# Layer-1 attention: cross rounds first, part of the queries', probabilities' and context's work on other engines

## The chip, the cores and the metric

The kernel runs on the eight cores of one Trainium2 chip. Each core does one of the eight sequences, and no core talks to another. The metric is device time in microseconds (us) of the slowest core. The engines are named as in the profile: PE (TensorE, matrix products), DVE (VectorE), ACT (ScalarE), POOL (GpSimd) and SP, whose queue sends the DMAs.

## The reference, cut to what matters

Four layers, each an attention to the context and a feed-forward part. The change touches the attention of layer 1 (`L1_xattn`), on 128 tokens of width 256:

```
ln_out = _ln(hidden_states, ln_w, ln_b)                  # 128 x 256
q  = _ln(_fp8_linear_pertensor(ln_out, wq,  ...))        # 16 heads of 128, per-head norm
k  = _ln(_fp8_linear_pertensor(ln_out, wk,  ...))        #  8 heads of 128
v  =     _fp8_linear_pertensor(ln_out, wv,  ...)
core = _gqa(q, k, v)                                     # softmax(q k / sqrt(128)) v, own keys
qx = _ln(_fp8_linear_pertensor(ln_out, wqx, ...))
kx, vx = split(cond @ w_kv_x);  kx = _ln(kx)             # keys and values of the context
xout = _gqa(qx, kx, vx)
catq = _div_clamp_fp8(concat(core, xout), proj_smooth)   # rounded to fp8
out  = (catq @ wproj) * scales
```

`_fp8_linear_pertensor` rounds its input to fp8 first, with a scale for each of q, qx, k and v. The keys and values of the context (`kx`, `vx`) depend on `cond` alone, not on the tokens.

## The kernel before

The layers follow one another as stages A to H; stage C is the attention of layer 1. Each engine runs a program of its own, in order, and waits on counting semaphores ("flags"). An engine that waits holds up all that is behind it in its program.

Stage C works in eight **rounds** of four heads. Rounds 0 to 3 are the own keys, 4 to 7 the context. Every second round "brings" four heads of keys and values, which serve two rounds. A round goes through these steps:

- PE: project the queries (`project_q`; two passes of 128x512), in rounds that bring them also keys and values (`project_k`, `project_v`, and `turn_k`); transpose the normalised queries (`turn_q`), `scores`, transpose the probabilities (`turn_p`), `weigh` (probabilities by values), `out_` (output projection, L854).
- DVE: per-head variances (`head_variances`, L722 to L727), normalise queries and keys (`head_normed`, L734), the largest score (`largest`, L1000), the inverse of the sum (L1004), and `rounded`: scale, clamp and the first part of rounding the context to fp8 (L1011, L1013, then `fp8_shift`, L740 to L742).
- POOL: the power -1/2 of the variance (`head_power`, L730), the product of probabilities and inverse sums (`probabilities`, L943), and `unshifted`, the last subtraction of the rounding (L950).
- ACT: `exps` (L907), and the copies out of PSUM `v_out`, `k_T`, `q_T` (L899), `p_T` (L915).

`C_slots` writes the rounds as a software pipeline: in slot n each engine goes through a fixed list of (lag, step) and does the step of round n - lag. The queries are projected in slot n, `scores` come with lag 2, `turn_p` with 3, `weigh` with 4, `rounded` with 5, `out_` with 6.

Ahead of the rounds, the tokens are normalised (`norm_stats` on DVE, `norm_power` on POOL, `normed` on DVE), transposed by PE, copied by ACT (`xT`, L873) and rounded to fp8 by `scaled_input` on DVE, ten small instructions for each of q, qx, k and v. The programs also hold, between these, steps of stage E that prepare its keys early (`E_project`, `E_key_steps`, `E_keys_whole`, `E_scaled_keys`, `E_rest_of_high`, `E_low`, `E_turn_keys`, `E_keys_T`). Stage C begins when DVE adds stage B's result to X (L228), and ends with the same line.

SP sends the weights in a fixed order. The query weights of the context (`C_qx`) go into space that stages A and B use, and are sent after B's end; the weights of layer 1's feed-forward part (`D_attention`, `D_ffn`) after round 6's values are projected.

Of the kernel before, what the change touches and what calls it, by code (L numbers as in the profile page):

```python
# [28 lines left out]
P = 128  # L29
NB = 8  # L30
D = 256
# [54 lines left out]
def program(nc, t, out):  # L86
    with ExitStack() as ctx:
# [385 lines left out]
        HQ_B = (4, 0)  # L473
# [31 lines left out]
        def B_tensor(pe):  # L505
# [30 lines left out]
            E_turn_keys(pe, 1)  # L536
            for n in range(2):
# [42 lines left out]
        def B_gpsimd(pool, ch):  # L580
            norm_power(pool, ch, LB, sixteenth=True)
            E_rest_of_high(pool, 0)
            E_low(pool, 0)
            E_scaled_keys(pool, 1)
            E_rest_of_high(pool, 1)
            E_low(pool, 1)
            E_scaled_keys(pool, 2)
            E_rest_of_high(pool, 2)

        def B_vector(dve, ch):  # L590
# [57 lines left out]
            C_prepare(dve, ch)  # L648
            dve.wait_ge(B_down.sem, B_down.at())
# [7 lines left out]
        for name, a, w, g in (("q", KC, 2048, "C_q"), ("k", KC, 1024, "C_k"), ("v", KC, 1024, "C_v"), ("kx", KC, 1024, "C_cross"),  # L657
                              ("vx", KC, 1024, "C_cross"), ("qx", KC, 2048, "C_qx"), ("proj", 32, D, "C_proj")):
# [14 lines left out]
        C_rstd = sb("C_rstd", [P, 3, 4])  # L673
        C_top = sb("C_top", [P, 2, 4])
# [23 lines left out]
        C_o, C_oread, C_shifted, C_cats = flag("C_o_E_pv", 8), flag("C_oread", 8), flag("C_shifted", 8), flag("C_cats_E_max", 8)  # L698
# [19 lines left out]

        def head_variances(ch, n, bank, square_):
# [12 lines left out]
        def head_normed(n, bank, dst):  # L732
            for h in range(4):
                last = nc.vector.tensor_scalar(dst[:, h, :], PS[:, bank, h * P:(h + 1) * P], C_moments[:, n, h, 0:1], C_rstd[:, n, h:h + 1],  # L734
                                               ALU.subtract, ALU.mult)
            return last

        def fp8_shift(ch, y, m, t):
# [3 lines left out]
            return nc.vector.tensor_tensor(t, y, m, ALU.add)  # L742

# [9 lines left out]
        cross = lambda u: u // 4  # L753
        quad = lambda u: (u // 2) % 2
        brings_kv = lambda u: u % 2 == 0
        pair = lambda u: u // 2

        def C_tensor(pe):
            turn_x(pe, LC, KV_BANK)
            E_project(pe, 3, (1,))  # L760
            E_turn_keys(pe, 2)
            keep_clock(S_BANK, 3)

            def project(bank, xs, w, c0):
                rows_ = lambda k: ctxT[:, 0, k, :] if xs == CONTEXT else C_xs[:, xs, k * P:(k + 1) * P]
                return matmuls(PS[:, bank, :], [(rows_(k), w[:, k, c0:c0 + 512]) for k in range(KC)])

            def project_k(u):
                if brings_kv(u):
                    if u == 0:  # L770
                        loaded(pe, "C_k")
                        pe.wait_ge(C_scaled.sem, C_scaled.at(0))
                    else:
                        pe.wait_ge(C_vdone.sem, C_vdone.at(pair(u) - 1))
                    if u == 4:
                        loaded(pe, "C_cross")
                    project(KV_BANK, CONTEXT if cross(u) else 2, wC["kx" if cross(u) else "k"], 512 * quad(u)).then_inc(C_k.sem, 1)

            def project_q(u):
                if u == 0:  # L780
                    loaded(pe, "C_q")
                    pe.wait_ge(C_scaled.sem, C_scaled.at(1))
                if u == 4:
                    loaded(pe, "C_qx")
# [3 lines left out]
                project(Q_BANK[u % 2], cross(u), wC["qx" if cross(u) else "q"], 1024 * quad(u) + 512 * (u % 2)).then_inc(C_q.sem, 1)  # L788

            def project_v(u):  # L790
                if brings_kv(u):
                    if u == 0:
                        loaded(pe, "C_v")
                        pe.wait_ge(C_scaled.sem, C_scaled.at(2))
                    pe.wait_ge(C_kns.sem, C_kns.at(pair(u)))
# [1302 lines left out]
```

## Time and profile before

| | |
|---|---|
| runs | 298.58 us median of 3 (298.1, 298.58, 316.1) |
| profiled execution | 300.48 us; its slowest core, core 6, spans 298.7 us |
| all cores of it | spans of 290.6 to 298.7 us |
| busy share of core 6's span | PE 76%, DVE 65%, ACT 43%, POOL 30% |
| stage C on core 6 | from 65.78 us to 158.49 us |
| chain that ended last | PE 35%, DVE 31%, issue 11%, ACT 9%, POOL 6%, DMA 5% |

Times in the rows are us from the start of core 6's span. A line of the timeline gives start, duration, engine, source line, operation, output <- inputs with partitions x elements and type, and the count of instructions merged in it; a bracket gives idle time ahead of it and who ended it. PE counts an fp32 product as two instructions. PEclk is the granted TensorE clock as a share of its full 2.4 GHz.

### The profile page before, as it was taken

Reading aid. Unit: us, or ns where it says so; the run is one execution under the profiler, and the core shown is the slowest. Engines: PE = TensorE matmul, PEld = TensorE weight load, DVE = VectorE, ACT = ScalarE, POOL = GpSimd, SP = SyncE. Lnnn points to the kernel's source line nnn. Section 1 sums busy time; section 2 is a strip of 40 time slices with the busy share of each in tenths; the row PEclk is TensorE's granted clock in tenths of the full one; section 3 lists DMA queues with packets and bytes.
Section 4 is the critical chain, followed back from the end, with each engine's and each line's share of the span. In section 5 each row is a group of like instructions: output and inputs, shape, how many; then the busy total and the mean of one; then the engine's idle time right before and its main releaser. Section 6 shows DMA issues by size and latency. Waiting matters only on the chain.

```text
span 298.7 us, 4101 instructions; the slowest of 8 cores (290.6 to 298.7 us)
## 1 busy us (share of the span) xinstructions
PE 227.5 (76%) x1448; PEld 167.6 (56%) x1448; DVE 194.4 (65%) x503; ACT 128.8 (43%) x281; POOL 90.5 (30%) x115
## 2 busy tenths in 40 slices
PE   1588767756848999997888998296677755995696
PEld 1476535644414666666767887283244344674595
DVE  4539579976897899997576390816789861545012
ACT  2116874572307455254303194012688972423330
POOL 4051215114411544445242651197132210100000
PEclk9869797959968999997999899759659795896578
DMA  5999960008004910059904890000000000000000
GB/s 132 351 317 357 298 231 0 0 0 292 4 1 140 360 64 0 1 190 295 311 7 152 302 327 19 0 0 3 0 0 2 0 2 0 1 2 0 0 0 18
DMA packets 7669, 31.22 MB, mean 105 GB/s; under 512 B 1993, under 2 KB 3666, under 8 KB 5346
## 3 DMA queue, kind: packets, MB, share of 16 engines
q1 hardware_dynamic: 7650, 30.98, 31.1%
q8 instruction: 11, 0.18, 0.3%
q14 instruction: 8, 0.07, 0.1%
HBM read 30.84 MB, written 0.13 MB: 104 GB/s over the span
## 4 chain that ended last, share of the span: by engine, by line
PE 35%; DVE 31%; issue 11%; ACT 9%; POOL 6%; DMA 5%; SPq 1%; POOLq 0%; ACTq 0%; DVEq 0%
PE PS L241 13%; PE PS L1331 4%; DVE small L1596 3%; DVE front L734 3%; DMA E_kv<-in_E_kv 3%; DMA back<-in_H_row 2%; PE PS L1164 2%; DVE C_stats L722 2%; POOL small L1569 2%; POOL C_cross_kv L1812 2%; SPq L1910 1%; PE PS L1864 1%; DVE front L1603 1%; DVE front L1013 1%; DVE front L742 1%
## 5 line engine op out<-in xcount | busy, mean ns | idle before, releaser
L241 PE MATMUL PS<-back,front 128*128 128x512 f32 (+1 forms) x52 | 26.4, 642 | 6.2 <-DVE front L972 5.0
L1331 PE MATMUL PS<-E_kv,ctxT 128*128 128x256 f32 x64 | 20.9, 485 | 4.7 <-DMA E_kv<-in_E_kv 3.1
L1549 ACT ACTIVATE front<-PS,small 128x1024 f32<-128x1024 f32 x16 | 19.3, 1208 | 6.0 <-POOL small L1569 6.0
L907 ACT ACTIVATE front<-PS,C_top 128x128 f32<-128x128 f32 x32 | 11.3, 365 | 21.8 <-DVE C_top L1000 21.8
L1331 PEld LDWEIGHTS PS<-E_kv,ctxT 128*128 128x128 f32 x64 | 15.8, 256 | 8.4 <-issue 5.3
L1596 DVE TENSOR_REDUCE small<-PS 128x1 f32<-128x1024 f32 x16 | 19.4, 1217 | 1.1 <-PE PS L1504 1.0
L730 POOL TENSOR_TENSOR C_rstd<-C_rstd,minus_half 128x4 f32<-128x4 f32 x12 | 12.1, 1010 | 26.3 <-DVE C_rstd L727 26.3
L241 PEld LDWEIGHTS PS<-back,front 128*128 128x128 f32 x52 | 10.2, 211 | 17.5 <-issue 14.8
L241 PE MATMUL PS<-front,back 128*128 128x128 f32 (+1 forms) x104 | 15.6, 315 | 2.6 <-DVE front L503 1.6
L734 DVE TENSOR_SCALAR front<-PS,C_moments,C_rstd 128x128 f32<-128x128 f32 x48 | 16.1, 403 | 2.2 <-POOL C_rstd L730 2.2
L1569 POOL TENSOR_SCALAR small<-small,ln 128x1 f32<-128x1 f32 x16 | 8.8, 553 | 26.0 <-DVE small L1596 26.0
L241 PEld LDWEIGHTS PS<-front,back 128*128 128x128 f32 (+1 forms) x104 | 13.8, 215 | 4.0 <-DVE front L503 2.1
L854 PE MATMUL PS<-back,front 128*128 128x256 f32 x64 | 15.3, 382 | 0.9 <-POOL front L950 0.8
L241 PEld LDWEIGHTS PS<-E_vq,front 128*128 128x128 bf16 x128 | 4.4, 99 | 19.3 <-ACT front L1543 16.6
L1504 PE MATMUL PS<-E_kT,front 128*128 128x512 bf16 x32 | 12.8, 505 | 2.8 <-ACT front L1549 1.6
L1603 DVE TENSOR_SCALAR front<-front 128x1024 bf16<-128x1024 f32 x16 | 11.1, 693 | 5.1 <-ACT front L1549 5.0
L241 PE MATMUL PS<-E_vq,front 128*128 128x16 bf16 x128 | 5.9, 173 | 10.5 <-ACT front L1543 10.4
L854 PEld LDWEIGHTS PS<-back,front 128*128 128x128 f32 x64 | 11.6, 190 | 3.0 <-POOL front L950 1.7
L1513 PE MATMUL PS<-ident_b,front 128*128 128x128 bf16 x128 | 12.8, 260 | 0.0
L943 POOL TENSOR_TENSOR front<-front,C_sum 128x512 f32<-128x512 f32 x8 | 8.3, 1041 | 12.4 <-DVE C_sum L1004 12.4
L722 DVE BATCH_NORM_STATS2 C_stats<-PS 128x6 f32<-128x128 f32 x48 | 10.6, 283 | 2.2 <-PE PS L241 1.7
L225 ACT COPY xT<-PS 128x256 f32<-128x256 f32 x5 | 1.9, 373 | 23.4 <-PE PS L220 23.4
(360 smaller groups left out, 576.4 us busy)
## 6 DMA issues: line engine op xcount, KB each, us to landing
back<-in_C_proj SPq DMA_DIRECT2D x1, 4096.0 KB, 13.5
back<-in_C_q SPq DMA_DIRECT2D x1, 2048.0 KB, 23.4
back<-in_C_qx SPq DMA_DIRECT2D x1, 2048.0 KB, 7.5
back<-in_F_w SPq DMA_DIRECT2D x2, 1024.0 KB
front<-in_B_gate SPq DMA_DIRECT2D x1, 1024.0 KB, 11.3
front<-in_B_up SPq DMA_DIRECT2D x1, 1024.0 KB, 13.4
front<-in_B_down SPq DMA_DIRECT2D x1, 1024.0 KB, 15.4
back<-in_C_k SPq DMA_DIRECT2D x1, 1024.0 KB, 16.2
```

The source lines that it names most:

```text
L241: last = nc.tensor.matmul(dst, a, b, start=n == 0, stop=n == len(pairs) - 1)
L722: ch.mark(nc.vector.bn_stats(C_stats[:, n, h, :], PS[:, bank, h * P:(h + 1) * P]))
L730: return nc.gpsimd.tensor_tensor(C_rstd[:, n, :], C_rstd[:, n, :], minus_half[:, 0:4], ALU.pow)
L734: last = nc.vector.tensor_scalar(dst[:, h, :], PS[:, bank, h * P:(h + 1) * P], C_moments[:, n, h, 0:1], C_rstd[:, n, h:h + 1], ALU.subtrac ...
L854: last = nc.tensor.matmul(PS[:, OUT_BANK, 0:D], C_[u % 2]["cat"][:, h, :], wC["proj"][:, 4 * u + h, :], start=u == 0 and h == 0, stop=u == ...
L1331: nc.tensor.matmul(PS[:, bank, b * D:(b + 1) * D], ctxT[:, 2 * r + b, k, :], wE_kv[:, k, half * D:(half + 1) * D], start=k == 0 and b == 0 ...
L1504: last = nc.tensor.matmul(PS[:, E_SCORES[u % 3] + n, :], E_qT[:, u % 2, u // 2, :], E_kT[:, u // 2, n * 512:(n + 1) * 512], start=True, st ...
L1513: last = nc.tensor.transpose(PS[:, E_PT, :].bitcast(BF16)[:, b * P:(b + 1) * P], E_pb[:, u % 2, b * P:(b + 1) * P], ident_b[:])
L1549: nc.scalar.activation(E_e[:, u % 2], two(E_SCORES[u % 3]), ACT.Exp, scale=small[:, u:u + 1], bias=small[:, 48 + u:49 + u], accum_out=smal ...
L1569: nc.gpsimd.tensor_scalar(small[:, 48 + u:49 + u], small[:, 80 + u:81 + u], small[:, 32 + u:33 + u], ln_255[:], ALU.mult, ALU.add).then_in ...
L1596: nc.vector.tensor_reduce(small[:, 80 + u:81 + u], two(E_SCORES[u % 3]), AX.X, ALU.max).then_inc(E_top.sem, 1)
L1603: nc.vector.tensor_scalar(E_pb[:, u % 2], E_e[:, u % 2], MAGIC, MAGIC - 1.0, ALU.add, ALU.subtract).then_inc(E_pbs.sem, 1)
```

## The change

- **Order.** Rounds 0 to 3 are now the context, 4 to 7 the own keys. The output weights and smoothing columns follow (`block_of`).
- **Context keys and values early.** The first four heads of `kx` are projected in stage B (`C_cross_keys(pe, 0)`), with their variances (DVE, ahead of the addition to X) and power (POOL). Normalising, transposing and copying them, and the values, happen while the tokens of stage C are being normalised; the second four heads come right after the first query projection. Rounds 2 and 4 bring own keys, round 1 the context's second heads; rounds 5 to 7 bring none.
- **Queries normalised by ACT**: four ACTIVATEs with scale and bias. POOL makes the bias from mean and power, so `power_q` has three instructions instead of one.
- **Probabilities scaled by ACT**: four ACTIVATEs with a scale, first in each slot of ACT's list. POOL's `probabilities` goes.
- **Rounding of the context finished by DVE**: POOL's `unshifted` goes, and `rounded` ends with the subtraction.
- **Around them.** DVE normalises X before `E_key_steps`; `E_keys_whole` comes after the first `scaled_input`; POOL's `E_low(2)` waits for the normalised tokens; three filler products (`keep_clock`) go; SP sends `C_q` where it sent `C_qx`, and `D_attention` after the fourth query projection.

```diff
             E_turn_keys(pe, 1)
+            C_cross_keys(pe, 0)
...
             E_rest_of_high(pool, 2)
+            C_power_k(pool, 0)
...
             C_prepare(dve, ch)
+            C_variances_k(dve, ch, 0)
...
-            C_slots([(0, project_k), (0, project_q), (1, project_v), (1, turn_k), (2, scores), (4, weigh), (3, turn_p), (6, out_), (1, turn_q),
+            project_q(0)
+            E_turn_keys(pe, 2)
+            C_cross_keys(pe, 1)
+            C_cross_values(pe, 1)
+            C_slots([(0, project_k), (0, next_q), (1, project_v), (1, turn_k), (2, scores), (4, weigh), (3, turn_p), (6, out_), (1, turn_q),
...
+            def normed_q(u):
+                act.wait_ge(C_qrstd.sem, C_qrstd.at(u))
+                if u >= 2:
+                    act.wait_ge(C_qturned.sem, C_qturned.at(u - 2))
+                for h in range(4):
+                    last = nc.scalar.activation(C_[u % 2]["qn"][:, h, :], PS[:, Q_BANK[u % 2], h * P:(h + 1) * P], ACT.Identity,
+                                                scale=C_rstd[:, 1 + u % 2, h:h + 1], bias=C_offset[:, u % 2, h:h + 1])
+                last.then_inc(C_qns.sem, 1)
...
+            def probabilities(u):
+                p = C_[u % 2]["p"]
+                act.wait_ge(C_recip.sem, C_recip.at(u))
+                for h in range(4):
+                    last = nc.scalar.activation(p[:, h, :], p[:, h, :], ACT.Copy, scale=C_sum[:, u % 2, h:h + 1])
+                last.then_inc(C_ps.sem, 1)
...
-            C_slots([(1, v_out), (1, k_T), (2, exps), (3, p_T), (1, q_T), (0, last_keys)])
+            C_slots([(3, probabilities), (1, v_out), (1, k_T), (2, exps), (0, normed_q), (3, p_T), (1, q_T), (0, last_keys)])
...
+                n = 1 + u % 2
+                offset = C_offset[:, u % 2, :]
+                ch.mark(nc.gpsimd.tensor_scalar(offset, C_moments[:, n, :, 0], -1.0, None, ALU.mult))
+                ch.link(head_power(n))
+                nc.gpsimd.tensor_tensor(offset, offset, C_rstd[:, n, :], ALU.mult).then_inc(C_qrstd.sem, 1)
...
-                fp8_shift(ch, c["y"], c["m"], c["t"]).then_inc(C_shifted.sem, 1)
+                ch.link(fp8_shift(ch, c["y"], c["m"], c["t"]))
+                if u >= 2:
+                    dve.wait_ge(C_outs.sem, C_outs.at(u - 2))
+                nc.vector.tensor_tensor(c["cat"], c["t"], c["m"], ALU.subtract).then_inc(C_cats.sem, 1)
...
-            C_slots([(3, inverse_sums), (5, rounded), (0, variances_k), (0, variances_q), (2, largest), (0, normed_k), (0, inputs), (0, normed_q), (0, cross_inputs)])
+            C_slots([(3, inverse_sums), (5, rounded), (0, variances_k), (0, inputs), (0, variances_q), (2, largest), (0, normed_k), (0, last_input)])
```

## Rows read from the trace of the kernel before

**Rows 1.** Stretches: length; busy us (count) of PE, PEld, DVE, ACT, POOL; PEclk; DMA.

```profile
100.70:134.20 33.50, 33.06 (x160) 22.51 (x160) 30.35 (x117) 16.17 (x54) 14.77 (x15) 1.00 0.26 88
...
134.20:142.00 7.80, 5.81 (x26) 5.09 (x27) 5.86 (x15) 3.92 (x16) 4.09 (x4) 0.78 0.98 296
```

**Rows 2.** Instructions of PE, in order of time: start, us; the wait ahead in brackets.

```profile
61.68 1.03 PE L540 MATMUL PS<-ident_b,back 128*128 128x128 bf16 x8 [3.85 <-DVE back L609]
...
79.13 3.67 PE L241 MATMUL PS<-back,front 128*128 128x512 f32 x8 [1.14 <-DVE front L972]
...
86.68 3.75 PE L241 MATMUL PS<-back,front 128*128 128x512 f32 x4 [3.88 <-DVE front L972]
...
97.03 1.05 PE L823 MATMUL PS<-front 128*128 128x128 f32 x8
...
120.75 1.06 PE L823 MATMUL PS<-C_cross_kv,front 128*128 128x128 f32 x8
...
125.12 1.88 PE L241 MATMUL PS<-back,front 128*128 128x512 f32 x4
...
136.19 2.01 PE L823 MATMUL PS<-C_cross_kv,front 128*128 128x128 f32 x8 [2.00 <-ACT front L899]
...
143.34 1.16 PE L823 MATMUL PS<-C_cross_kv,front 128*128 128x128 f32 x8 [0.87 <-ACT front L899]
```

**Rows 3.** The chain that ended last: start, us, what.

```profile
159.37 7.11 DMA back<-in_H_row
```

**Rows 4.** Instructions of DVE in two rounds, and the one that ends the stage.

```profile
113.10 0.66 DVE L1011 TENSOR_TENSOR front<-PS,C_inv 128x512 bf16<-128x512 f32 x1
...
113.79 0.66 DVE L1013 TENSOR_SCALAR front<-front 128x512 bf16<-128x512 bf16 x1
...
114.48 0.29 DVE L740 TENSOR_SCALAR front<-front 128x512 uint16<-128x512 uint16 x1
...
115.14 0.69 DVE L742 TENSOR_TENSOR front<-front 128x512 f32<-128x512 bf16 x1
...
115.75 0.88 DVE L722 BATCH_NORM_STATS2 C_stats<-PS 128x6 f32<-128x128 f32 x4
...
117.22 0.69 DVE L1000 TENSOR_REDUCE C_top<-PS 128x4 f32<-128x512 f32 x1
...
158.49 0.48 DVE L228 SCALAR_TENSOR_TENSOR X<-PS,C_out_scale,X 128x256 f32<-128x256 f32 x1 [3.32 <-PE PS L854]
```

**Rows 5.** Instructions of DVE up to the first scores.

```profile
65.78 0.48 DVE L228 SCALAR_TENSOR_TENSOR X<-PS,small,X 128x256 f32<-128x256 f32 x1 [1.65 <-PE PS L547]
...
70.25 0.41 DVE L208 TENSOR_SCALAR xn<-X,moments,rstd 128x256 f32<-128x256 f32 x1
...
71.29 0.43 DVE L1428 TENSOR_SCALAR back<-back 128x512 f32<-128x512 f32 x1
...
83.88 0.47 DVE L965 TENSOR_SCALAR front<-xT,C_inv 128x128 bf16<-128x128 f32 x2
...
86.49 1.36 DVE L734 TENSOR_SCALAR front<-PS,C_moments,C_rstd 128x128 f32<-128x128 f32 x4
```

**Rows 6.** Instructions of POOL.

```profile
67.98 0.57 POOL L205 TENSOR_TENSOR rstd<-rstd,minus_half 128x1 f32<-128x1 f32 x1
...
110.03 1.01 POOL L730 TENSOR_TENSOR C_rstd<-C_rstd,minus_half 128x4 f32<-128x4 f32 x1 [0.71 <-DVE C_rstd L727]
...
113.26 1.04 POOL L943 TENSOR_TENSOR front<-front,C_sum 128x512 f32<-128x512 f32 x1 [2.22 <-DVE C_sum L1004]
```

**Rows 7.** Instructions of ACT.

```profile
71.25 0.81 ACT L873 ACTIVATE xT<-PS,C_col 128x128 f32<-128x128 f32 x2 [4.63 <-PE PS L220]
...
133.47 0.37 ACT L907 ACTIVATE front<-PS,C_top 128x128 f32<-128x128 f32 x1 [2.78 <-DVE C_top L1000]
...
135.33 0.81 ACT L899 ACTIVATE front<-PS,C_col 128x512 f32<-128x512 f32 x1
```

**Rows 8.** DMA issues: times issued, KB, us from issue to landing.

```profile
back<-in_C_qx SPq DMA_DIRECT2D x1, 2048.0 KB, 7.5
```

More of the change, by code:

```diff
@@ L656, in program @@
         wC, n_ = {}, 0
-        for name, a, w, g in (("q", KC, 2048, "C_q"), ("k", KC, 1024, "C_k"), ("v", KC, 1024, "C_v"), ("kx", KC, 1024, "C_cross"),
-                              ("vx", KC, 1024, "C_cross"), ("qx", KC, 2048, "C_qx"), ("proj", 32, D, "C_proj")):
+        for name, a, w, g in (("kx", KC, 1024, "C_cross"), ("vx", KC, 1024, "C_cross"), ("qx", KC, 2048, "C_qx"), ("k", KC, 1024, "C_k"),
+                              ("v", KC, 1024, "C_v"), ("q", KC, 2048, "C_q"), ("proj", 32, D, "C_proj")):
             wC[name], n_ = view(back, n_, a, w)
@@ L742, in fp8_shift, with C_project, C_cross_keys @@
             return nc.vector.tensor_tensor(t, y, m, ALU.add)
+        def C_project(pe, bank, xs, w, c0):
+            rows_ = lambda k: ctxT[:, 0, k, :] if xs == CONTEXT else C_xs[:, xs, k * P:(k + 1) * P]
+            return matmuls(PS[:, bank, :], [(rows_(k), w[:, k, c0:c0 + 512]) for k in range(KC)])
+        def C_cross_keys(pe, p):
+            loaded(pe, "C_cross")
+            if p:
+                pe.wait_ge(xT_ready.sem, xT_ready.at(LC))
+            C_project(pe, K_BANK[p], CONTEXT, wC["kx"], 512 * p).then_inc(C_k.sem, 1)
@@ new lines, in C_cross_values, with C_turn_k, C_v_out @@
+        def C_cross_values(pe, p):
+            if p:
+                pe.wait_ge(C_kns.sem, C_kns.at(0))
+            C_project(pe, V_BANK[p], CONTEXT, wC["vx"], 512 * p).then_inc(C_v.sem, 1)
+        def C_turn_k(pe, p):
+            pe.wait_ge(C_kns.sem, C_kns.at(p))
+            for h in range(4):
+                last = nc.tensor.transpose(PS[:, T_BANK, h * P:(h + 1) * P], C_kn[:, h, :], ident[:])
+            last.then_inc(C_kturned.sem, 1)
+        def C_v_out(act, p):
+            act.wait_ge(C_v.sem, C_v.at(p))
+            nc.scalar.activation(flat((C_vx if p < 2 else C_vs)[:, 4 * (p % 2):4 * (p % 2) + 4, :]), PS[:, V_BANK[p], :], ACT.Copy,
+                                 scale=1.0 if p < 2 else scalar[:, 3:4]).then_inc(C_vdone.sem, 1)
@@ new lines, in C_k_T, with C_power_k @@
+        def C_k_T(act, p):
+            act.wait_ge(C_kturned.sem, C_kturned.at(p))
+            h = 6 if p < 2 else 2
+            nc.scalar.activation(flat((C_kxT if p < 2 else C_kT)[:, 4 * (p % 2):4 * (p % 2) + 4, :]), PS[:, T_BANK, :], ACT.Identity,
+                                 scale=c_head[:, h:h + 1], bias=c_head[:, h + 1:h + 2]).then_inc(C_kTs.sem, 1)
+        def C_power_k(pool, p):
+            pool.wait_ge(C_kvar.sem, C_kvar.at(p))
+            head_power(0).then_inc(C_krstd.sem, 1)
@@ L872, in C_scalar @@
             for k in range(KC):
-                last = nc.scalar.activation(xT[:, k, :], PS[:, KV_BANK, k * P:(k + 1) * P], ACT.Identity, scale=c_ln_w[:, k:k + 1],
+                last = nc.scalar.activation(xT[:, k, :], PS[:, P_BANK, k * P:(k + 1) * P], ACT.Identity, scale=c_ln_w[:, k:k + 1],
                                             bias=c_ln_b[:, k:k + 1])
             last.then_inc(xT_ready.sem, 1)
+            C_v_out(act, 0)
+            C_k_T(act, 0)
             E_values_read(act, 3)
```

185 lines of the change are left out of this document (83 added, 102 removed).

## The prediction

> **What bounds the kernel now.** I read the table of stretches first, then the timeline of each engine through stage C, and last the chain of waits past its end. In the middle of the stage PE has instructions for 33.06 of 33.50 us at a granted clock of 1.00, and DVE for 30.35; ACT and POOL are under half [rows 1]. So the middle runs at PE's pace with DVE right behind, and DVE work taken away there can't give more than PE leaves. Ahead of it and behind it PE waits: 1.14 us for the first query projection, 3.88 us before the first values, 2.00 us before the scores of round 6 [rows 2]. After the stage's end SP sends the next weights, and a transfer of 7.11 us is what the chain follows [rows 3]. It starts from the end of stage C, so I count what the stage loses or gains as what the kernel does. The stage ends at 158.49 (start of the last L228, [rows 4]); its three parts are: up to the first scores at 97.03, from there to the last scores at 143.34 (seven rounds, 46.3 us), and the 15.15 us behind [rows 2, 4].
>
> **Up to the first scores.** Now X is normalised at 70.25, though its factor is ready at 68.55 (67.98 + 0.57): `E_key_steps` stands ahead of it [rows 5, 6]. In the new order it starts at 68.6 and ends at 69.0. From its old end (70.66) to the end of the copy `xT` (72.06) it is 1.40 us [rows 5, 7]; the key steps now lie beside that. `xT` is there at 70.4. One `scaled_input` takes 2.61 us (83.88 to 86.49), so the query projection may start at 73.0, 6.1 us before the 79.13 of now; but DVE sets what follows. Its list: `E_keys_whole` 1.06 (70.66 to 71.72), `scaled_input(2)`, variances of the queries (1.47, from 115.75 to 117.22) and of the second context keys, `scaled_input(3)`, variances of round 1's queries [rows 4, 5].
>
> Beside the two scaled inputs POOL now works on E's keys. What that costs shows at L1013: 0.66 us with POOL's L943 running until 114.30, while L740, of the same size, takes 0.29 [rows 4, 6]. Such an instruction seems to be held until POOL's ends. The price of one meeting lies between 0 and L943's 1.04; I take 0.9 for the first input, and 1.2 for the second, which may meet two POOL instructions (bound 2.05).
>
> The sum: 73.0 + 1.06 + (2.61 + 0.9) + 1.47 + 1.47 + (2.61 + 1.2) + 1.47 = 85.8. Then POOL: the power, 1.01, and two small instructions that no row prices (between 0 and the 0.57 of the one-column power; I take 0.25 each), 1.6 with the hand-over: 87.4 [rows 6]. Then ACT normalises round 1's queries. The nearest row is L873, same tile, scale and bias: 0.81 for two, 0.45 the second by itself, so 0.36 + 0.36 + 0.36 + 0.45 = 1.53: 89.0. Behind it in ACT's queue stands `q_T(0)`, 0.81 [rows 7], though its input is ready long before; then PE's key transpose, 0.45. First scores at **90.4, a lead of 6.6 us**. The context's first keys and values cost no time here: PE's projection lies in a wait of 3.85 us before 61.68, and DVE's variances (1.47) in its wait of 1.65 us before L228 at 65.78 [rows 2, 5]. Without that cover they cost up to 1.9 and 1.5. POOL's power of these keys (1.01 behind 65.8) is through by about 67, when `norm_power` gets its moments; if it is late, X waits up to 0.4 us.
>
> **The rounds.** PE's share of a round without keys is 4.37 (120.75 to 125.12: scores, weigh, both transposes, output) and 1.71 for the queries (1.88 less the overlap with the next), 6.1 [rows 2]. A slot with a key or value projection, all of them before the output products begin, has at most 6.1 - 1.7 + 1.7 + 0.45 = 6.5. ACT's circle (exponentials and `p_T` 1.86, normalising 1.53, `q_T` 0.81, then PE's scores 1.05 and DVE's maximum 0.69) is 5.95 [rows 2, 4, 7].
>
> DVE loses 1.3 us of normalising per round (1.36, L734) and gains a subtraction, 0.61 from the distance L742 to L722 [rows 4, 5]. But there is a **circle through ACT** that the normalising covers today. The inverse sum of round n stands first in DVE's slot, and waits for exponentials that began only when the maximum, last in DVE's slot before, was there. Today DVE normalises queries meanwhile. Afterwards it stands still for the exponentials' 1.5 us, and what is queued behind (`rounded`, the next variances and maximum) stands with it. The circle: 0.1 + `rounded` 2.65, less 0.37 because POOL's product no longer meets L1013, plus 0.1 for one more wait, + 0.61 + variances 1.47 + maximum 0.69 + exponentials 1.5 + hand-overs 0.1 = **6.85 us**. That is longer than PE's and ACT's, and than the 6.6 of a round now (46.3 / 7). Six rounds at 6.85 and the last at 5.4, which has no variances any more, make 46.5: **0.2 us lost**. Key work leaves the last rounds and DVE 0.7 per round, and the circle takes both.
>
> **Behind the rounds.** Last scores 1.05, maximum 0.69, exponentials 1.5, then three roundings at 3.0 (2.65 - 0.37 + 0.1 + 0.61), out 1.9, hand-overs 0.3: 14.45. **0.7 us gained**: POOL's hop goes, DVE's own time grows.
>
> **The clock.** After the waits of 3.88 and 2.00 us the same products took twice as long (3.75 for 1.88 at 86.68; 2.01 for 1.05 at 136.19), so PE stood at 1.2 of 2.4 GHz; in the second stretch the mean was 0.78, that is 3.4 of 7.8 us at half, 1.7 us of work lost. A wait of 1.14 us had no such effect (3.67 for eight at 79.13) [rows 1, 2]. The times of now hold two such losses. Afterwards PE waits before the first scores, some 3 us (what it has to do till then is done by about 87, an estimate), and about 2.4 each in the last slot without an output product and behind the last query projection (6.85 less 4.4). The first costs its whole 1.7; the other two what the circle's spare time (6.85 - 6.1) doesn't hide, 0.75 each: **3.2 us** lost.
>
> **Queues and loads.** `C_q` takes the place of `C_qx`, as large; it lands in 7.5 us, long before round 4 [rows 8]. `D_attention` and `D_ffn` go out earlier, because the own values end by slot 5. `C_proj` still follows E's last key transposes, now in slot 2, four slots ahead of its first use. POOL's `E_low(2)` has a new wait for the normalised tokens (69.0); behind it stand E's keys, which no score needs. POOL loses L943 and L950. I put these at nothing.
>
> The Trainium skill, "ScalarE: Activation LUTs", section Rules for kernel authors, tells to use VectorE, not ScalarE, for additions and products, which speaks against two of these moves. The trace has 0.45 for such an ACTIVATE beside 1.36 / 4 on DVE [rows 5, 7], so the rule holds mildly here. The page's section What ACT_TABLE_LOAD costs gives 186 ns + 0.833 ns per element and 93 ns for each pointer operand, overlapping by 93 ns; by it four normalisings would be an estimated 1.64 instead of 1.53, which ACT's circle of 5.95 can hold.
>
> **The sum.** 6.6 - 0.2 + 0.7 - 3.2 = 3.9, with rounding 4.0. The profiled execution's 300.48 (span 298.7) would become 296.5. It lies 1.9 above the median 298.58, so I forecast **294.6**, 1.3% less. About 2% (6.0 us) is what a measurement of this kernel can tell from no change.
>
> **Rivals.**
> - *The clock holds.* The new waits lie apart, and one of 1.14 us did no harm [rows 2]. Then 7.1 us are gained: **291.4**. Against it: 2.00 was enough before.
> - *The circle costs more.* If L1013 is slow in itself, each round is 7.2, and seven rounds and three roundings lose 0.37 ten times, 3.7: **298.3**. For it: I saw no L1013 without POOL beside it. Against it: L740 and L1013 have the same shape and differ in the arithmetic alone.
> - *ACT becomes the bound.* Its circle of 5.95 has 0.9 to spare. If the four normalisings took 0.3 us more each, it would be 7.15 and the loss 2 to 3 us more than forecast: **297.5**. Against it: L873 is the same operation on the same tile. The rule of the Trainium skill, "ScalarE: Activation LUTs", Rules for kernel authors, would lead here.
> - *Slower by lost clock.* DVE's circle makes PE wait in every round, where now it doesn't for 33 us [rows 1]. If each of seven rounds falls to half clock and PE's 6.1 grow by 1.7 to 7.8, it passes the circle (6.85); with the two keyed rounds and the first stretch at their full 1.7, that is 5 x 1.0 + 3 x 1.7 = 10.1 in place of 3.2: **301.5**. It decides from two more half-clock rounds than I count; stretches of double length would make it 308.
>
> **How the numbers follow.** Forecast 0.50, clock holds 0.22, circle 0.14, ACT 0.07, lost clock 0.07. The range must take in 291.4, and with some of the 2.1 us that the meetings with POOL may not cost, 290.0; on the other 298.3 and a little, 299.5. Faster by over 2% (below 292.6): the clock rival and a rest of the forecast, 0.25. Slower by over 2% (above 304.6): half of the lost-clock case and what I don't see, 0.05. Within: 0.70.
>
> **What would show it.** First scores of stage C near 90 to 92 us; L1013 at 0.3 us; on DVE an idle 1.5 us ahead of every L1004 from the fourth round on, put down to the exponentials; scores 6.9 us apart in the middle; PE's granted clock below 1.00 between 100 and 134. It is wrong if ACT is found busy while DVE waits for its normalised queries, if the scores of the rounds come closer than 6.5 us, or if stage D no longer starts from this stage's end.

## The result, and the profile after

The changed kernel took 295.1 us (median of 14 runs), the kernel before 298.5 beside it. Some runs of either kernel are a few per cent longer at a lower granted clock, and the profiled executions of these two, 300.48 and 297.23 us, are of that kind; the ratio without such runs is 0.987, 95% interval 0.984 to 0.990. That is 3.9 us less, inside the 2% that count as no change here. Forecast were 294.6 and 4.0 us. The slowest core of the profiled execution after the change is 7, with a span of 295.4.

The first view answers [rows 1]: stretches of stage C on core 7 (length; busy us and count of PE, PEld, DVE, ACT, POOL; PEclk; DMA share; GB/s). The second line ends at the first scores, the last begins with the last ones.

```profile
69.37:94.63 25.26, 19.01 (x69) 10.36 (x69) 22.97 (x90) 9.78 (x19) 12.07 (x19) 0.90 0.24 87
...
100.00:134.00 34.00, 29.63 (x148) 20.09 (x146) 23.86 (x92) 29.09 (x94) 8.14 (x16) 1.00 0.89 300
134.00:143.25 9.25, 6.31 (x28) 5.20 (x28) 6.24 (x14) 6.10 (x20) 0.00 (x0) 0.82 0.01 2
143.25:158.07 14.82, 13.82 (x70) 11.56 (x71) 9.45 (x21) 4.85 (x18) 0.00 (x0) 1.00 0.00 0
```

In the middle PE was full before (33.06 of 33.50); now it has 4.4 us free in 34, and DVE has 10; ACT is busy for 29.09. No engine's work fills the stretch, so waits between engines set the pace. PE's instructions on core 7, to be set beside [rows 2]:

```profile
65.81 1.03 PE L548 MATMUL PS<-front,back 128*128 128x256 bf16 x8 [0.43 <-ACT back L577]
...
93.72 1.12 PE L768 MATMUL PS<-ident,front 128*128 128x128 f32 x4 [2.73 <-ACT front L952]
94.63 1.92 PE L866 MATMUL PS<-C_cross_kv,front 128*128 128x128 f32 x8
...
129.25 1.16 PE L866 MATMUL PS<-front 128*128 128x128 f32 x8 [0.49 <-ACT front L952]
...
136.08 1.16 PE L866 MATMUL PS<-front 128*128 128x128 f32 x8 [2.20 <-ACT front L952]
137.08 1.57 PE L890 MATMUL PS<-front 128*128 128x256 f32 x4
138.44 1.06 PE L877 MATMUL PS<-ident,front 128*128 128x128 f32 x4
139.29 2.66 PE L899 MATMUL PS<-back,front 128*128 128x256 f32 x8
...
143.25 1.16 PE L866 MATMUL PS<-front 128*128 128x128 f32 x8 [0.87 <-ACT front L952]
```

After waits of 2.73 and 2.20 us products go at half clock (1.92 for 1.05) or partly so (1.57 for 1.03; 2.66 for 1.89). Both waits end with ACT's `q_T` (L952). DVE on core 7, for [rows 4, 5]:

```profile
66.86 1.07 DVE L719 TENSOR_SCALAR C_col<-C_col 128x4 f32<-128x4 f32 x1
...
69.24 0.23 DVE L739 TENSOR_SCALAR C_rstd<-C_moments,C_square 128x4 f32<-128x4 f32 x1
69.37 0.48 DVE L228 SCALAR_TENSOR_TENSOR X<-PS,small,X 128x256 f32<-128x256 f32 x1
...
119.84 0.18 DVE L1052 RECIPROCAL C_sum<-C_sum 128x4 f32<-128x4 f32 x1 [1.57 <-ACT front L960]
120.63 0.29 DVE L1059 TENSOR_SCALAR front<-front 128x512 bf16<-128x512 bf16 x1
...
126.68 0.18 DVE L1052 RECIPROCAL C_sum<-C_sum 128x4 f32<-128x4 f32 x1 [1.57 <-ACT front L960]
...
133.51 0.18 DVE L1052 RECIPROCAL C_sum<-C_sum 128x4 f32<-128x4 f32 x1 [1.57 <-ACT front L960]
...
158.07 0.48 DVE L228 SCALAR_TENSOR_TENSOR X<-PS,C_out_scale,X 128x256 f32<-128x256 f32 x1 [2.09 <-PE PS L899]
```

The forecast circle is there: inverse sums 6.84 and 6.83 us apart, each behind 1.57 us put down to the exponentials; the limiting (L1059, L1013 before) takes 0.29 instead of 0.66. Not forecast is the start: the product that ends stage B is done at 66.84, and the addition comes at 69.37, with no wait of its own, because DVE is still at the key variances.

The whole time varies by a per cent or more from run to run, so the variants below are also compared by stage: the distance between DVE's additions to X (L228), median of the eight cores of one profiled execution. Stage C is cut at the first and the last scores. The parts are medians by themselves and needn't add up. The cores of one execution don't all lose clock at the same places, so a median can differ by that alone. The column "full clock" gives stage C by the cores whose PEclk is 1.00 in each distance from the first scores to the last, with the number of such cores. In the change and in "queries on DVE" there is none; there it is a sum (~) of the stretches of cores that ran at 1.00 in them.

| kernel | stage B | stage C | to first scores | first to last | behind | C, full clock (cores) | ratio to before, 95% |
|---|---|---|---|---|---|---|---|
| before | 33.75 | 92.71 | 31.26 | 46.32 | 15.14 | 90.8 (2) | |
| the change | 34.27 | 88.09 | 24.34 | 48.93 | 14.82 | ~85.7 | 0.987 (0.984–0.990) |
| order alone | 33.89 | 85.15 | 23.54 | 46.37 | 15.23 | 85.1 (5) | 0.983 (0.975–0.991) |
| engine moves alone | 33.59 | 92.16 | 31.01 | 46.33 | 14.82 | 92.2 (8) | 0.998 (0.993–1.004) |
| change, queries on DVE | 33.95 | 89.32 | 23.55 | 50.24 | 15.55 | ~87.6 | 0.983 (0.976–0.991) |
| change, probabilities on POOL | 33.95 | 87.70 | 24.34 | 48.20 | 15.18 | 86.3 (1) | 0.980 (0.974–0.986) |
| change, subtraction on POOL | 34.55 | 84.63 | 24.61 | 45.23 | 14.79 | 84.4 (4) | 0.978 (0.972–0.984) |
| change, q_T first | 33.96 | 85.14 | 21.93 | 48.39 | 14.82 | 83.5 (3) | 0.978 (0.969–0.987) |
| … and rounding first | 34.07 | 82.73 | 21.95 | 45.64 | 15.14 | 82.7 (5) | 0.976 (0.967–0.985) |
| change, key variances later | 33.51 | 87.88 | 25.82 | 46.97 | 14.81 | 87.2 (2) | 0.986 (0.979–0.994) |
| change, PE filler | 33.91 | 85.87 | 24.33 | 46.72 | 14.82 | 85.9 (7) | 0.981 (0.973–0.989) |
| q_T first, subtraction on POOL | 33.95 | 81.87 | 21.93 | 45.15 | 14.79 | 81.8 (5) | 0.967 (0.960–0.974) |
| … and rounding first | 33.95 | 82.02 | 21.94 | 45.15 | 14.92 | 82.0 (6) | 0.965 (0.960–0.970) |
| … and key variances later | 33.59 | 83.50 | 23.43 | 45.14 | 14.92 | 83.5 (5) | 0.966 (0.960–0.972) |

By stage the change gives 4.62 in C and loses 0.52 in B: 4.1 us, near the 3.9 of the whole time. At full clock it would give 5.1 in C (90.8 less 85.7). Most intervals of the whole time overlap, so verdicts among variants rest on the stages, that is on one execution's eight cores each.

### The profile page after: what moved, and what is told of

Read it like the earlier page. It is cut to its first block, busy times and chain, and to the rows that moved or that the text cites. A ratio compares the mean times of both kernels' runs of the same rounds, so it can differ in the third digit from the quotient of the medians.

```text
span 295.4 us, 4123 instructions; the slowest of 8 cores (286.9 to 295.4 us)
## 1 busy us (share of the span) xinstructions
PE 222.1 (75%) x1442; PEld 163.1 (55%) x1442; DVE 187.8 (64%) x479; ACT 148.9 (50%) x345; POOL 77.1 (26%) x115
## 4 chain that ended last, share of the span: by engine, by line
PE 38%; DVE 25%; ACT 11%; issue 8%; DMA 7%; POOL 7%; SPq 1%; POOLq 0%; ACTq 0%; DVEq 0%
PE PS L241 12%; PE PS L1380 6%; DMA E_kv<-in_E_kv 4%; DVE small L1645 3%; DMA back<-in_H_row 3%; ACT front L960 2%; PE PS L1213 2%; DVE C_stats L734 2%; POOL small L1618 2%; PE PS L1875 2%; DVE front L748 2%; POOL C_cross_kv L1861 2%; PE PS L899 2%; SPq L1959 1%; ACT front L935 1%
## 5 line engine op out<-in xcount | busy, mean ns | idle before, releaser
L1380 PE MATMUL PS<-E_kv,ctxT 128*128 128x256 f32 x64 | 19.5, 459 | 8.1 <-DMA E_kv<-in_E_kv 6.4
L241 PE MATMUL PS<-back,front 128*128 128x512 f32 (+1 forms) x52 | 24.1, 601 | 1.0 <-ACT front L1604 0.7
L1380 PEld LDWEIGHTS PS<-E_kv,ctxT 128*128 128x128 f32 x64 | 14.7, 238 | 11.4 <-issue 8.8
L241 PE MATMUL PS<-front,back 128*128 128x128 f32 (+1 forms) x104 | 16.9, 330 | 2.6 <-DVE front L503 1.6
L241 PEld LDWEIGHTS PS<-front,back 128*128 128x128 f32 (+1 forms) x104 | 14.5, 223 | 4.3 <-DVE front L503 2.1
L935 ACT ACTIVATE front<-PS,C_offset,C_rstd 128x128 f32<-128x128 f32 x32 | 12.2, 483 | 5.5 <-POOL C_offset L1002 5.5
L1553 PE MATMUL PS<-E_kT,front 128*128 128x512 bf16 x32 | 11.1, 445 | 3.4 <-ACT front L1598 2.2
L1562 PE MATMUL PS<-ident_b,front 128*128 128x128 bf16 x128 | 12.1, 251 | 0.1
L220 PE MATMUL PS<-ident,xn 128*128 128x128 f32 x8 | 2.4, 400 | 11.2 <-DVE xn L208 11.2
```

Source lines behind the costliest of these rows:

```text
L241: last = nc.tensor.matmul(dst, a, b, start=n == 0, stop=n == len(pairs) - 1)
L935: last = nc.scalar.activation(C_[u % 2]["qn"][:, h, :], PS[:, Q_BANK[u % 2], h * P:(h + 1) * P], ACT.Identity, scale=C_rstd[:, 1 + u % 2, ...
L1380: nc.tensor.matmul(PS[:, bank, b * D:(b + 1) * D], ctxT[:, 2 * r + b, k, :], wE_kv[:, k, half * D:(half + 1) * D], start=k == 0 and b == 0 ...
L1553: last = nc.tensor.matmul(PS[:, E_SCORES[u % 3] + n, :], E_qT[:, u % 2, u // 2, :], E_kT[:, u // 2, n * 512:(n + 1) * 512], start=True, st ...
L1562: last = nc.tensor.transpose(PS[:, E_PT, :].bitcast(BF16)[:, b * P:(b + 1) * P], E_pb[:, u % 2, b * P:(b + 1) * P], ident_b[:])
```

## The experiments

All rows below are of core 1, which has the median pattern in the changed kernel, unless another is named.

**The two halves.** The first kernel keeps only the order and the early keys, and puts all three engine moves back:

```diff
-    C_slots([(3, probabilities), (1, v_out), ..., (0, normed_q), (3, p_T), (1, q_T), (0, last_keys)])            # ACT
+    C_slots([(1, v_out), (1, k_T), (2, exps), (3, p_T), (1, q_T), (0, last_keys)])
-    C_slots([(0, power_k), (0, power_q), (0, last_keys)])                                                        # POOL
+    C_slots([(3, probabilities), (0, power_k), (0, power_q), (0, last_keys), (5, unshifted)])
-    C_slots([..., (2, largest), (0, normed_k), (0, last_input)])                                                 # DVE
+    C_slots([..., (2, largest), (0, normed_k), (0, normed_q), (0, last_input)])
```

> The new order and the early keys alone: queries normalised by VectorE, probabilities scaled and the last subtraction done by GpSimd, as in the kernel before. Theory 1 (the forecast's): the gain is the earlier start of the rounds, which the order brings, and the rounds pay for the engine moves. Two normalisings of 1.36 us come back into VectorE's list ahead of the first scores, so the lead falls from the 6.0 us that the changed kernel shows to about 3.5 to 5; the rounds keep their 6.6 us (the normalising hides the exponentials again) and the part behind the last scores its 15.15. Together 2.5 to 4.5 us under the kernel before: ratio 0.985 to 0.992, about that of the change. Theory 2 (rival): the gain is VectorE's and GpSimd's work going to ScalarE, and the order alone gives nothing: 0.997 to 1.003.

Ratio 0.983; stage C 85.15, which is 7.6 us under before and 2.9 under the whole change. Theory 2 is out. Theory 1 has the place right and the size too small: the first scores come 7.7 us earlier, not 3.5 to 5, since with no normalising in ACT's queue `q_T` doesn't stand behind one.

The second kernel is before with the three moves alone, in its old order.

> The three engine moves alone, in the kernel before: its order of rounds, its keys and its loads stay. Theory 1: the rounds get VectorE's circle of 6.85 us instead of 6.6, and the key work (variances 1.47 and normalising 1.36) still falls into four of the eight rounds, where the circle has no room for it: 7 x 0.25, with up to 2.8 us in two rounds more, less 0.7 behind the last scores and 1.3 ahead of the first: from 1 us less to 4 us more than the kernel before, ratio 0.997 to 1.013. Theory 2: most of the change's gain is here, 0.985 to 0.990.

0.998, stage C 0.55 us shorter, the rounds as long as before (46.33, 46.32). The moves bring nothing by themselves, and in the new order they cost 2.9 us by the medians. Lost clock is in both figures: the last distance of scores before is 7.15 us on six cores, 5.50 on two, and with the moves 5.5 on all. At full clock the moves cost 1.4 us in the old order and 0.6 in the new one.

**Which move costs?** Each put back alone. First the queries to DVE:

```diff
-    last = nc.scalar.activation(qn[:, h, :], PS[...], ACT.Identity, scale=C_rstd[...], bias=C_offset[...])       # ACT
+    last = nc.vector.tensor_scalar(qn[:, h, :], PS[...], C_moments[...], C_rstd[...], ALU.subtract, ALU.mult)    # DVE
```

> The changed kernel with the normalising of the queries back on VectorE (and GpSimd's two small instructions for it gone); probabilities on ScalarE and the last subtraction on VectorE stay. The order alone had stage C at 85.15 us (median of the cores) where the change has 88.09, and with the copy of the turned queries ahead of the normalising it was 85.14. Theory 1: the 2.9 us are the place of the normalising in ScalarE's queue, ahead of that copy; the first scores come 23.5 us after the stage's start, as with the order alone, the circle has its cover back (rounds near 6.6), and stage C takes 84.8 to 86.0. Rival: the subtraction and the probabilities cost as much; VectorE then has 0.61 more per round than with the order alone, and stage C stays at 87 to 88.5.

89.32: neither; longer than the change itself. My theory of that moment, that the place in ACT's queue was all of the cost, fell. DVE's rows of this kernel show one part of why:

```profile
120.61 1.37 DVE L1038 TENSOR_SCALAR front<-PS,C_moments,C_rstd 128x128 f32<-128x128 f32 x4 [0.53 <-POOL C_rstd L742]
121.89 0.17 DVE L1048 RECIPROCAL C_sum<-C_sum 128x4 f32<-128x4 f32 x1
...
127.67 1.37 DVE L1038 TENSOR_SCALAR front<-PS,C_moments,C_rstd 128x128 f32<-128x128 f32 x4 [0.53 <-POOL C_rstd L742]
128.96 0.17 DVE L1048 RECIPROCAL C_sum<-C_sum 128x4 f32<-128x4 f32 x1
```

The wait for the exponentials is gone, covered as it was before; but with normalising and subtraction both on DVE its list is 7.07 us long, with 0.53 of waiting for POOL's power in it. That is 0.23 per round over the change. The larger part is ahead of it, in the second distance of scores: 9.83 us, where the change has 7.67.

```profile
103.12 0.65 PE L877 MATMUL PS<-ident,front 128*128 128x128 f32 x4 [1.91 <-ACT front L959]
104.36 0.66 PE L857 MATMUL PS<-ident,front 128*128 128x128 f32 x4 [0.58 <-ACT front L779]
104.86 5.29 PE L241 MATMUL PS<-back,front 128*128 128x512 f32 x8
```

PE waits for the scaled probabilities, and the projections behind it take 5.29 us for 3.60. The one core that kept its clock there needs 8.13, so 1.7 us of the 89.32 are lost clock, and at full clock the rival's 87 to 88.5 holds. So the normalising may go to ACT, if the subtraction comes to DVE; the subtraction is the thing to look at:

```diff
-    ch.link(fp8_shift(ch, c["y"], c["m"], c["t"]))
-    nc.vector.tensor_tensor(c["cat"], c["t"], c["m"], ALU.subtract).then_inc(C_cats.sem, 1)                      # DVE
+    fp8_shift(ch, c["y"], c["m"], c["t"]).then_inc(C_shifted.sem, 1)
+    nc.gpsimd.tensor_tensor(c["cat"], c["t"], c["m"], ALU.subtract).then_inc(C_cats.sem, 1)                      # POOL
```

> The changed kernel with the last subtraction of the rounding back on GpSimd; queries and probabilities stay with ScalarE. It shortens VectorE's circle by 0.61 us, from 6.84 to 6.2, and puts GpSimd's hop back behind the rounds (15.15 instead of 14.82). Theory 1 (the circle sets the rounds, as the forecast had it): four or five rounds are 0.3 to 0.6 us shorter, stage C 86.0 to 87.2 instead of 88.09. Rival: in the changed kernel the copy of the turned queries behind the normalising, and what TensorE loses at its lower clock behind the waits, set the rounds; the circle only waits elsewhere: 88.0 to 88.5.

84.63: theory 1's direction, and more than its 86.0 to 87.2. By the medians the subtraction costs 3.5 us of stage C, at full clock 1.3. The circle is 6.12 (115.40 to 121.52 below), 0.7 less than in the change.

```profile
115.40 0.18 DVE L1060 RECIPROCAL C_sum<-C_sum 128x4 f32<-128x4 f32 x1 [1.57 <-ACT front L961]
...
121.52 0.18 DVE L1060 RECIPROCAL C_sum<-C_sum 128x4 f32<-128x4 f32 x1 [1.57 <-ACT front L961]
```

But the gain doesn't lie evenly over the rounds: the last four distances of scores are 6.3, 7.9, 6.5, 7.2 in the change and 5.9, 6.2, 6.5, 5.5 here. Two of them are 1.7 us shorter, more than the subtraction is long: these are the two in which PE loses clock in the change, as the filler below shows.

The probabilities, put back on POOL:

> The changed kernel with the scaling of the probabilities back on GpSimd (one product of 1.04 us instead of ScalarE's four, 1.30). Theory 1 (VectorE's circle sets the rounds): the limiting of the context meets GpSimd's product again and takes 0.66 instead of 0.29 us, so the circle grows from 6.84 to 7.2 and stage C takes 88.5 to 90.5 instead of 88.09. Rival (ScalarE's queue sets them): 1.3 us less in ScalarE's queue ahead of the exponentials lets the rounds come closer: 86 to 87.5.

87.70, between the two. Theory 1's mechanism is there to the digit, three times over; here two of its rows:

```profile
115.47 0.66 DVE L1057 TENSOR_SCALAR front<-front 128x512 bf16<-128x512 bf16 x1
...
121.88 0.18 DVE L1050 RECIPROCAL C_sum<-C_sum 128x4 f32<-128x4 f32 x1 [1.57 <-ACT front L960]
122.67 0.66 DVE L1057 TENSOR_SCALAR front<-front 128x512 bf16<-128x512 bf16 x1
...
129.08 0.18 DVE L1050 RECIPROCAL C_sum<-C_sum 128x4 f32<-128x4 f32 x1 [1.57 <-ACT front L960]
```

The limiting takes 0.66 and the circle is 7.20; ACT's shorter queue gives back 1.2 (the second distance of scores 6.5 instead of 7.7, where the change has PE wait 1.43 us for the probabilities). The move of the probabilities is worth half a microsecond at full clock (86.3, on one core, against 85.7), and nothing that the medians show.

**What the clock costs.** Filler products, whose result nobody reads, ahead of the scores of rounds 4 and 6; DVE's and ACT's work is untouched.

```diff
             def scores(u):
+                if u == 4 or u == 6:
+                    pe.wait_ge(C_vdone.sem, C_vdone.at(3))
+                    keep_clock(KV_BANK, 6)
```

> The changed kernel with six products that nobody reads, 128x256 each, in TensorE's queue ahead of the scores of rounds 4 and 6, where it waits 1.8 and 2.0 us and the products behind the wait take up to 1.9 for 1.03 us. It does work that the kernel does not need; the output stays. Theory 1: each of these waits costs 1.65 us by the lower clock behind it (distance of the last two scores 7.2 us on seven cores, 5.5 on the eighth), more than the 0.75 that the forecast put down; with the filler the scores stand 5.5 to 6.6 apart there and stage C takes 85.5 to 86.9 instead of 88.09. Rival: the waits come back elsewhere or the filler delays the scores: 87.7 to 89.

85.87, theory 1. The same stretch, 117 to 141 us, of the change and then with the filler:

```profile
117.00:141.00 24.00, 19.91 (x98) 16.45 (x99) 15.65 (x47) 16.90 (x57) 2.86 (x6) 0.86 0.40 128
```

```profile
117.00:141.00 24.00, 23.09 (x130) 19.17 (x128) 16.28 (x47) 18.25 (x66) 2.85 (x6) 1.00 0.35 112
```

PEclk goes from 0.86 to 1.00, though PE has more to do. DVE's circle stays at 6.84 in this kernel. So 2.2 us of the change's rounds were lost clock, which filling PE's two waits gives back. The change's own execution splits them, as waits of the same kind and nearly the same length left the clock alone on core 3. Its scores of rounds 4 to 7, on core 1 and then on core 3:

```profile
118.24 1.16 PE L866 MATMUL PS<-front 128*128 128x128 f32 x8 [1.83 <-ACT front L952]
...
126.11 1.05 PE L866 MATMUL PS<-front 128*128 128x128 f32 x8
...
132.61 1.72 PE L866 MATMUL PS<-front 128*128 128x128 f32 x8 [1.98 <-ACT front L952]
...
139.77 1.16 PE L866 MATMUL PS<-front 128*128 128x128 f32 x8 [0.87 <-ACT front L952]
```

```profile
119.53 1.16 PE L866 MATMUL PS<-front 128*128 128x128 f32 x8 [1.83 <-ACT front L952]
...
126.37 1.16 PE L866 MATMUL PS<-front 128*128 128x128 f32 x8 [0.50 <-ACT front L952]
...
133.21 1.16 PE L866 MATMUL PS<-front 128*128 128x128 f32 x8 [2.21 <-ACT front L952]
...
138.70 1.16 PE L866 MATMUL PS<-front 128*128 128x128 f32 x8 [0.87 <-ACT front L952]
```

From the scores of round 4 to those of round 6 core 1 takes 14.37 us and core 3 13.68: the first loss costs 0.7, as the next round takes up the rest. The last distance is 7.16 and 5.49: the second loss costs its whole 1.7.

**ACT's order.** The copy of the turned queries, and that of the probabilities, ahead of the next normalising:

```diff
-    C_slots([(3, probabilities), (1, v_out), (1, k_T), (2, exps), (0, normed_q), (3, p_T), (1, q_T), (0, last_keys)])
+    C_slots([(3, probabilities), (1, v_out), (1, k_T), (2, exps), (3, p_T), (1, q_T), (0, normed_q), (0, last_keys)])
```

> The changed kernel with one edit in ScalarE's slot: the copy of a round's turned queries (and that of the turned probabilities) ahead of normalising the next round's queries, not behind it. In the changed kernel ScalarE stands from 87.2 to 91.50 before the normalising of round 1, and the copy of round 0 (0.79 us), whose input is there at 87.1, goes at 92.88. Theory 1: the first scores then wait only for the second context keys (normalised 91.13) and their turn, 0.6: 91.8 to 92.5 instead of 94.63, and TensorE's clock does not fall on the way. The rounds stay with VectorE's circle, 6.84: the whole is 2.0 to 3.0 us faster than the change, ratio to the kernel before 0.977 to 0.981. Rival: VectorE's list (the variances of round 1 and of the second keys) is what the rounds really start from, so an earlier first score only waits longer at the first maximum: 0 to 0.7 us, 0.984 to 0.987.

0.978 and 85.14: theory 1. ACT in the change, and then with the edit:

```profile
83.75 0.62 ACT L773 ACTIVATE C_cross_kv<-PS 128x512 f32<-128x512 f32 x1
88.12 1.50 ACT L935 ACTIVATE front<-PS,C_offset,C_rstd 128x128 f32<-128x128 f32 x4 [3.76 <-POOL C_offset L1002]
89.50 0.79 ACT L952 ACTIVATE front<-PS,C_col 128x512 f32<-128x512 f32 x1
```

```profile
87.01 0.62 ACT L773 ACTIVATE C_cross_kv<-PS 128x512 f32<-128x512 f32 x1
87.55 0.78 ACT L952 ACTIVATE front<-PS,C_col 128x512 f32<-128x512 f32 x1
91.93 1.50 ACT L935 ACTIVATE front<-PS,C_offset,C_rstd 128x128 f32<-128x128 f32 x4 [3.61 <-POOL C_offset L1002]
```

ACT waited 3.76 us for the next queries' factors with a copy behind it that could have gone at once. It gives 2.4 us before the first scores. The 85.14 holds a new loss of clock: the second distance of scores is 9.3 to 9.4 us on five cores and 7.7 on the other three, whose stage C takes 83.5. In the rounds the circle is now clean: inverse sums at 112.84, 119.68, 126.52, 133.36, 138.73, that is 6.84 three times and 5.37 without variances.

**Is the circle real?** To that edit, one more in DVE's list:

```diff
-    C_slots([(3, inverse_sums), (5, rounded), (0, variances_k), ...])
+    C_slots([(5, rounded), (3, inverse_sums), (0, variances_k), ...])
```

> The changed kernel with the copy of the turned queries ahead of the normalising (as in the run before) and one more edit: in VectorE's slot the rounding of the context stands ahead of the inverse sums, so that it no longer waits for the exponentials. With the first edit alone the inverse sums stood 6.84 us apart three times over, each behind an idle 1.57 us put down to the exponentials, and stage C took 85.14. Theory 1 (the circle is real): the idle goes, the rounds are set by TensorE's 6.1 and stage C takes 82.8 to 84.3, the first scores at 21.9 as before. Rival: TensorE's own wait takes its place, because the scaled probabilities come 2.9 us later and the products with the values with them: 84.8 to 86.5.

82.73: theory 1's direction, and its number in part by luck. The median core lost clock in the second distance of scores in the run before (9.3 us) and kept it in this one (7.7). Among cores that kept it stage C goes from 83.53 to 82.68, so breaking the circle is worth 0.85 us: one distance is 5.6 instead of 6.7, and the part behind 0.3 longer. The whole time has 0.976 after 0.978. DVE no longer waits for exponentials between 105 and 150 us; its waits there are for PE, as in these rows:

```profile
131.60 0.69 DVE L1048 TENSOR_REDUCE C_top<-PS 128x4 f32<-128x512 f32 x1 [1.28 <-PE PS L866]
...
137.84 0.69 DVE L1048 TENSOR_REDUCE C_top<-PS 128x4 f32<-128x512 f32 x1 [1.61 <-PE PS L866]
```

**Stage B's end.** The key variances behind the addition:

```diff
             C_prepare(dve, ch)
-            C_variances_k(dve, ch, 0)
...
             norm_stats(dve, ch, LC)
-            C_normed_k(dve, 0)
+            C_variances_k(dve, ch, 0)
             normed(dve, LC)
+            C_normed_k(dve, 0)
```

(and POOL's power of these keys behind that for X.)

> The changed kernel with the first context keys' variances (1.46 us, 67.91 to 69.37) moved on VectorE from ahead of the addition that ends stage B to behind the statistics of the new X, and their normalising behind that of X; GpSimd's power of them goes behind the power for X. In the changed kernel the product ends at 66.84 and the addition starts at 69.37. Theory 1: these variances are what stage B waits for, so stage B ends about 1.4 us earlier and X is normalised about 1.4 us earlier, since the variances now lie beside GpSimd's power; the key normalising that goes behind it costs the scaled inputs nothing, as it is only moved: 1.0 to 1.5 us faster than the change, ratio to the kernel before 0.982 to 0.984. Rival: VectorE's list up to the first scores has the same sum in either order, so what stage B gives the list takes back: 0 to 0.4 us, 0.986 to 0.987.

The rival: stage B is 0.76 shorter, and the way to the first scores 1.48 longer. DVE's list is the same, wherever the addition stands in it. The whole is 0.986, since the rounds lost less clock this time (at full clock stage C is 1.5 longer than in the change).

**Together.** `q_T` first and the subtraction on POOL; then the rounding first as well; then the key variances too.

> The changed kernel with two of the edits that gained by themselves: the copy of the turned queries ahead of the normalising (stage C 85.14 by itself) and the last subtraction on GpSimd (84.63 by itself; 88.09 with neither). Theory 1 (two places: the first gives its 2.4 us before the first scores, the second shortens the circle to 6.2 and with it the waits of TensorE): nearly the sum, 81.5 to 82.8. Rival (both take away the same waits of TensorE, so that the second finds nothing left): 84.0 to 85.0.

> The run before with the rounding ahead of the inverse sums as well, which took stage C from 85.14 to 82.73 when the subtraction was VectorE's. There ScalarE then waited up to 1.04 us for the turned queries, and TensorE 0.53 for the scaled probabilities. Theory 1: rounding is 0.6 us shorter, the inverse sums come that much earlier, and the 0.53 goes: stage C 80.8 to 82.3, the fastest of all, 0.968 to 0.975 of the kernel before. Rival: the circle was the only thing that the order of the two broke, and with 6.2 it no longer binds above TensorE's 6.1; the scaled probabilities come later for it: 0 to 1.5 us above the run before.

> The run before with the first context keys' variances behind the addition that ends stage B, which by itself made stage B 0.76 us shorter (33.51 instead of 34.27) but put the first scores 1.48 us further from that addition. Theory 1: the end of stage B is worth what it gains, as X is normalised earlier: the two stages together 0.5 to 1.0 us shorter than in the run before. Rival: VectorE's list up to the first scores has the same sum, and what stage B gives, the first part of stage C takes back: together within 0.4 us, or up to 0.7 longer as it was ahead of the first scores then.

The first two edits add up (81.87; theory 1; at full clock 85.7 less 2.2 and 1.3 is 82.2, and 81.8 was measured), 0.967 of before; against the change's 0.987 that is some 2% less. Rounding first brings nothing more (82.02; its rival): with the subtraction away the circle is 6.1, no longer above PE's round. Moving the key variances gives 0.36 in stage B and takes 1.48 in C, worse than its rival said. The three whole times, 0.967, 0.965 and 0.966, don't tell them apart.

## Why the prediction came out right, step by step

- **Up to the first scores: right.** Forecast 24.6 us from the addition (90.4 less 65.78), measured 24.34 (median) and 25.26 (slowest core). The terms hold too: on core 1 DVE's list ends 20.0 us after the addition, as forecast, with 0.8 us for each of the two meetings with POOL where 0.9 and 1.2 were put down. The order alone shows that this is where the gain comes from.
- **"The context's first keys and values cost no time": wrong.** Stage B grew by 0.52 us in the median, by 1.1 on the three cores where one DVE instruction (L719) met POOL, and on the slowest of them the addition came 2.5 us after its product. The cover counted on was DVE's wait of 1.65 [rows 5], which was a wait for a product that took 1.86 us; now it takes 1.03 to 1.65. Still, the run with the variances moved behind the addition gained nothing.
- **The circle: right.** Forecast 6.85, measured 6.84, 6.12 without the subtraction and 7.20 with POOL's product; broken, it gave 0.85 us on the cores that kept their clock. Seven distances of 46.5 were forecast, and at full clock they are 46.6. That is in part luck, as the circle's idle 1.57 us starts only at the fourth inverse sum, and the four distances ahead of its rounds are 6.3 to 7.7. The rival "the circle costs more" is out: L1059 takes 0.29 with POOL quiet.
- **The clock: wrong in two of three places.** The first scores were to lose 1.7 us; on five cores they ran at full clock (1.06), on three, the slowest among them, at half (1.92). In the rounds I counted 0.75 twice. The first of these two losses cost 0.7, as the circle's spare time hides the rest. The second cost 1.7: I subtracted spare time there too, though by my own count the last round has no variances and takes 5.4 us, less than PE's 6.1. The median core lost 2.4 in all, where 3.2 were counted.
- **ACT's circle of 5.95: it never set the pace.** The rival "ACT becomes the bound" is not what happened: a normalising is 0.476 in the median, four of them 1.50, as costed. ACT's order did cost something. That `q_T` stands behind the normalising, and that behind a wait (3.76 us on core 1), is in the sum for the first scores, and it held; putting `q_T` first was worth 2.4 us there. The wait for the probabilities in the second distance is in no term.
- **Behind the rounds: 0.7 forecast, 0.32 measured.** The three roundings are 3.04 apart, as counted; the rest is 0.4 in the hand-overs around them.
- **The total** is near because errors cancelled: in medians, 6.9 gained to the first scores where the net forecast was 4.9 (6.6 less 1.7), 2.6 lost in the rounds where 1.7 were counted, 0.5 lost in stage B, 0.3 instead of 0.7 behind. That gives 4.1; forecast were 4.0.
- **The signs.** The idle 1.57 us, L1059's 0.29 and stage D's start from this stage's end came as named. PEclk below 1.00 between 100 and 134 came on six cores, not on cores 3 and 7. Scores closer than 6.5 us, named as a sign of being wrong, came too: 6.4 and 6.3 ahead of the circle's rounds.

What stays open: why the same program loses the clock on some cores and not on others, after the same wait. One lead: the three cores whose first scores ran at half clock are those where L719 was held and stage B took 34.8 to 34.9 us instead of 33.9 to 34.3. With the order alone and with the rounding first, too, the three cores with a held L719 are exactly those whose stage C was longer, by about 1.6 and 2.2 us. With `q_T` first others lost as well, so that is not all of it, and no run shows that it is the cause.

## What to carry to other kernels

Work that is taken off an engine may have been the cover of a wait; ask what stands still in its place, and in an in-order queue put what is ready ahead of what has to wait. A change that bundles a new order with new homes for the work is worth splitting: here the order gained 7.6 us of the stage (5.7 at full clock), and one of three moves, 0.61 us long, gave back 1.3 at full clock and 3.5 with the lost clock. A wait that drops PE's clock cost the whole loss where the round behind had no spare time (1.7 us here), and less where it had (0.7). Before two variants are compared by a median over cores, look which cores lost clock: of the 2.4 us that the rounding first seemed to give, 0.85 were left.

## What the runs showed of the hardware

- A short DVE instruction can be held until a POOL instruction ends. L719 on four columns took 1.06 or 1.07 us on three cores and 0.17 on five. On core 7 POOL was busy from 66.75:

```profile
66.75 1.15 POOL L1450 TENSOR_TENSOR back<-back 128x512 f32<-128x512 f32 x1 [6.67 <-ACT back L1411]
```

  It ended at 67.90 and L719 at 67.93. I had expected this for 128x512, not that it costs four columns as much. The Trainium skill, "SBUF — State Buffer", section SBUF: two separate sides, says that DVE and POOL share a pair of ports, and that a DVE instruction in a two-port mode, or with two inputs in SBUF against a POOL instruction that reads there, and the POOL instruction exclude each other: whichever starts first holds the pair for its whole instruction. This trace agrees in the wait to the end; it doesn't show in which mode L719 ran.
- Where no spare time hid it, lost clock came in one size. With `q_T` first, three cores had the second and third scores 7.7 us apart and the other five 9.3 to 9.4, with the same instructions; in the change the last two scores stand 7.2 us apart on seven cores and 5.5 on one. The step is about 1.65 us both times.
